# ScalarE's Silu in place of Sigmoid and a product, in the shared units of a small mixture-of-experts layer

## The chip, the cores and the metric

The kernel runs on one core of a Trainium2 chip. The metric is the device time of one launch in microseconds (us), the median of several runs. The core has five engines, each with its own queue, which run in parallel and wait for each other through semaphores: TensorE (PE, matrix products into PSUM; its weight loads are shown apart as PEld), VectorE (DVE, elementwise work and reductions), ScalarE (ACT, functions by table, copies), GpSimd (POOL) and SyncE (SP, which here only issues DMAs).

## What is computed

The input x has 16 sequences of 256 tokens with 256 features. Two stages run on it, both as a residual. The first is a product with a 256x256 weight, modulated for each sequence. The second is a layer with one shared part and eight experts, of which a router picks two for each token:

```python
def _L1_cond_ref(x, t_emb, router_w, router_t_w, router_bias, sw1, sw3, sw2, rw1, rw2):
    x_flat = x.reshape(N, C)                                   # 4096 tokens, 256 features
    shared_out = einsum('nh,dh->nd', silu(x_flat @ sw1.T) * (x_flat @ sw3.T), sw2)   # 512 hidden
    s = sigmoid(x_flat @ router_w.T + t_bias_flat)
    _, topk_idx = top_k(s + router_bias, 2)
    combine = ...                                              # the two gates of a token, normalised
    H = gelu(einsum('nd,ehd->enh', x_flat, rw1))               # 8 experts, 128 hidden each
    O = einsum('enh,edh->end', H, rw2)
    routed_out = einsum('end,ne->nd', O, combine)
    return (shared_out + routed_out) / 3
```

For the shared part write a = x·sw1ᵀ and b = x·sw3ᵀ; what is needed is silu(a)·b, where silu(a) = a·sigmoid(a). Every matrix product is made of three TensorE products, since each operand is split into a high part and a low remainder.

## The kernel before

Tokens are taken in 8 chunks of 512, with features on the partitions. The hidden layer is cut into 12 units of 128: units 0 to 3 are the shared part (SU = 4), units 4 to 11 are the experts. Each unit has a first layer (x2 times its weights, into one of four PSUM banks `first_ps`; a shared unit takes two banks, a and b), a nonlinear step and a second layer that adds into `out_ps`. For one shared unit u the work goes like this:

- TensorE computes a, signals `a_done[u]`, then b, and signals `b_done[u]` (`first_layer`).
- ScalarE applies Sigmoid to a and writes `nonlin` (L473, signal `nonlin_done`).
- VectorE multiplies `nonlin` by a, still in its PSUM bank (L662, signal `silu_done`), and then by b (L674, signal `hid_done`); the result is `hid`.
- ScalarE copies `hid` into its rounded high part `hid_hi` (L485), GpSimd subtracts that for the low part `hid_lo` (L796), and TensorE multiplies both by the second layer's weights (`second_layer`), three units later (LAG = 3).

An expert's unit is alike with Gelu on ScalarE (L477) and one product on VectorE (L674), by `comb_b`, the token's gate for that expert, which comes back by DMA from the routing.

A bank of `first_ps` is used again after four blocks. `bank_free` holds TensorE back until its old content has been read: for an a block until `silu_done[u]`, for a b block until `hid_done`, for an expert until `nonlin_done`. So block 4 (a of unit 2) waits for unit 0, and block 8 (the first expert, unit 4) waits for the a block of unit 2.

Each engine's order is written out by hand: `first_chunk` for chunk 0, `chunk` for the others (a loop over chunks 1 to 6, then chunk 7 by itself). Within them the next chunk is prepared: its modulation, its logits, and its router scores, which are two small Sigmoid calls on ScalarE (`router_score`, L458 and L459). In the first chunk ScalarE also splits weights between the nonlinear steps (L463, L467). VectorE's `ranks` and `gates` turn the scores into gates.

ScalarE holds one set of functions at a time. Where the next function is not in the set that is loaded, the compiler puts an ACT_TABLE_LOAD into ScalarE's queue ahead of it; it is not in the source. The lines below are those of the kernel before.

Of the kernel before, what the change touches and what calls it, by code (L numbers as in the profile page):

```python
# [7 lines left out]
ALU = mybir.AluOpType  # L8
ACT = mybir.ActivationFunctionType
# [14 lines left out]
SU = HS // P  # L24
U = SU + E
RING = 4
WARM = 19
MOD_AT = 5
BANKS = 4
# [23 lines left out]
def cond_resid_kernel(nc, x, w0, small, w1, w2, out):  # L53
# [6 lines left out]
    with ExitStack() as ctx:  # L60
        def sb(name, shape, dt=F32):
            return ctx.enter_context(nc.sbuf_tensor(name, shape, dt))

        def psum(name, shape):
            return ctx.enter_context(nc.psum_tensor(name, shape, F32))

        def sem(name):
            return ctx.enter_context(nc.semaphore(name))

        def sems(name, n):  # L70
            return [sem(f"{name}{j}") for j in range(n)]
# [48 lines left out]
        nonlin = sb("nonlin", [P, RING, T])  # L120
# [7 lines left out]
        first_ps = [psum(f"first_ps{j}", [P, T]) for j in range(BANKS)]  # L128
# [40 lines left out]
        comb_b_in = sems("comb_b_in", E // 2)  # L169
        a_done, b_done = sems("a_done", SU), sems("b_done", SU)  # L170
        h_done = sems("h_done", E)
        silu_done = sems("silu_done", SU)

        nonlin_done, hid_done = sems("nonlin_done", RING), sems("hid_done", RING)
        hi_done, lo_done = sems("hi_done", RING), sems("lo_done", RING)
# [11 lines left out]
        def turn(u, k):  # L187

            return k * (U // RING) + u // RING + 1
# [56 lines left out]
        def _(pe):  # L246
# [89 lines left out]
            def bank_free(m, k, first):  # L336

                n = m - BANKS
                if n < 0:
                    if first:  # L340
                        return
                    n, k = n + 2 * SU + E, k - 1
                u = n // 2 if n < 2 * SU else n - SU
                if n >= 2 * SU:
                    pe.wait_ge(nonlin_done[u % RING], turn(u, k))
                elif n % 2:
                    pe.wait_ge(hid_done[u % RING], turn(u, k))
                else:
                    pe.wait_ge(silu_done[u], k + 1)

            def first_layer(u, k, par, first):
                if first and 0 < u < SU and (2 * u * P) % W1C == 0:
                    pe.wait_ge(w1_lo_done[2 * u * P // W1C], 1)
                if first and u >= SU and (u + SU) * P % W1C == 0:
                    pe.wait_ge(w1_lo_done[(u + SU) * P // W1C], 1)
                if u == 0:
                    bank_free(0, k, first)
                    bank_free(1, k, first)
                    first_blocks([0, 1], k, par, [a_done[0], b_done[0]], first)
                elif u < SU:  # L360
                    bank_free(2 * u, k, first)
                    first_blocks([2 * u], k, par, [a_done[u]], first)
                    bank_free(2 * u + 1, k, first)
                    first_blocks([2 * u + 1], k, par, [b_done[u]], first)
                else:
                    bank_free(SU + u, k, first)
                    first_blocks([SU + u], k, par, [h_done[u - SU]], first)
# [68 lines left out]
        def _(act):  # L436
# [32 lines left out]
            def nonlinear(u, k):  # L469
                r = u % RING  # L470
                if u < SU:
                    act.wait_ge(a_done[u], k + 1)
                    nc.scalar.activation(nonlin[:, r, :], first_ps[2 * u % BANKS][:],  # L473
                                         ACT.Sigmoid).then_inc(nonlin_done[r], 1)
                else:
                    act.wait_ge(h_done[u - SU], k + 1)
                    nc.scalar.activation(nonlin[:, r, :], first_ps[(SU + u) % BANKS][:],  # L477
                                         ACT.Gelu).then_inc(nonlin_done[r], 1)
# [8 lines left out]
            def first_chunk():  # L487
                x2_split(0, 0)
                w1_split(1)
                nc.scalar.activation(score[:, 0, 0:1], comb_pad[:, 0, 0:1], ACT.Sigmoid)  # L490
                w2_split(0)
                nonlinear(0, 0)
                w1_split(2)
                nonlinear(1, 0)
                hidden_hi(0, 0, True)
                router_score(0)
                w2_split(1)
                hidden_hi(1, 0, True)
                nonlinear(2, 0)
                nonlinear(3, 0)  # L500
                scaled_hi(1, 1)
                hidden_hi(2, 0, True)
                w1_split(3)
                hidden_hi(3, 0, True)
                nonlinear(SU, 0)
                for u in range(SU + 1, U):
                    nonlinear(u, 0)
                    if u == MOD_AT + 3:
                        router_score(1)
                    hidden_hi(u - 1, 0, True)  # L510
                    if u == MOD_AT + 2:
                        w2_split(2)
                    if u == MOD_AT + 4:
                        x2_split(1, 1)
# [41 lines left out]
        def _(dve):  # L556
            V = nc.vector
# [99 lines left out]
            def hidden(u, k, first):  # L657
                r = u % RING
                if u < SU:

                    dve.wait_ge(nonlin_done[r], turn(u, k))
                    V.tensor_tensor(nonlin[:, r, :], nonlin[:, r, :], first_ps[2 * u % BANKS][:],  # L662
                                    ALU.mult).then_inc(silu_done[u], 1)
                    dve.wait_ge(b_done[u], k + 1)
                    dve.wait_ge(silu_done[u], k + 1)
                    factor, value = nonlin[:, r, :], first_ps[(2 * u + 1) % BANKS][:]
                else:

                    dve.wait_ge(comb_b_in[(u - SU) // 2], 16 * (k + 1))
                    dve.wait_ge(nonlin_done[r], turn(u, k))  # L670
                    factor, value = nonlin[:, r, :], comb_b[:, u - SU, :]
                if u >= RING or not first:
                    dve.wait_ge(lo_done[r], turn(u, k) - 1)
                V.tensor_tensor(hid[:, r, :], factor, value, ALU.mult).then_inc(hid_done[r], 1)  # L674
# [12 lines left out]
            def first_chunk():  # L687
                w1_low(1)
                hidden(0, 0, True)
                dve.wait_ge(tb_mm, 1)  # L690
                V.tensor_copy(tb_all[:], tb_ps).then_inc(tb_all_done, 1)
                dve.wait_ge(tb_all_done, 1)
                logits(0)
                hidden(1, 0, True)
                ranks(0)
                hidden(2, 0, True)
                gates(0, True)
                hidden(3, 0, True)
                scaled_lo(1, 1)
                for u in range(SU, U):  # L700
                    hidden(u, 0, True)
                    if u == MOD_AT:
                        residual(1, 1)
                        logits(1)
                    if u == MOD_AT + 2:
                        ranks(1)
                    if u == MOD_AT + 3:
                        gates(1, False)
                    if u == MOD_AT + 4:
                        x2_low(1, 1)  # L710
# [73 lines left out]
            r = (U - 1) % RING  # L784
# [99 lines left out]
```

## Time and profile before

| | |
|---|---|
| median of 3 runs | 355.7 us (355.68 to 355.81) |
| the profiled execution | 356.06 us |
| its span, first to last instruction | 354.3 us |
| TensorE busy | 349.1 us, 99% |
| VectorE busy | 193.7 us, 55% |
| ScalarE busy | 163.7 us, 46% |
| GpSimd busy | 143.1 us, 40% |

The span is what the trace covers; 1.76 us of the profiled execution lie outside it. Busy shares say how full an engine is, not which one sets the end: for that one looks at who waits for whom. An engine that sits idle costs time only where the engine that sets the end waits for it. The granted TensorE clock was 1.00 throughout.

### The profile page before, as it was taken

Reading aid. Unit: us, or ns where it says so; the run is one execution under the profiler, and the core shown is the slowest. Engines: PE = TensorE matmul, PEld = TensorE weight load, DVE = VectorE, ACT = ScalarE, POOL = GpSimd, SP = SyncE. Lnnn points to the kernel's source line nnn. Section 1 sums busy time; section 2 is a strip of 40 time slices with the busy share of each in tenths; the row PEclk is TensorE's granted clock in tenths of the full one; section 3 lists DMA queues with packets and bytes.
Section 4 is the critical chain, followed back from the end, with each engine's and each line's share of the span. In section 5 each row is a group of like instructions: output and inputs, shape, how many; then the busy total and the mean of one; then the engine's idle time right before and its main releaser. Section 6 shows DMA issues by size and latency. Waiting matters only on the chain.

```text
span 354.3 us, 4674 instructions
## 1 busy us (share of the span) xinstructions
PE 349.1 (99%) x1601; PEld 278.6 (79%) x1601; DVE 193.7 (55%) x418; ACT 163.7 (46%) x286; POOL 143.1 (40%) x108
## 2 busy tenths in 40 slices
PE   8999999999999999999999999999999999999996
PEld 8688788788887888878887788878888788888884
DVE  5796397664455645556455572655625665243223
ACT  4864566344614546154371454615444245515331
POOL 1596554235512444125531344413553144513541
PEclk9999999999999999999999999999999999999999
DMA  7806117103410043100431013310311103301001
GB/s 254 329 1 228 71 33 266 61 0 121 145 62 32 4 154 142 59 0 24 156 118 59 0 68 112 118 59 0 116 64 59 59 0 120 110 10 62 0 0 60
DMA packets 9453, 29.55 MB, mean 83 GB/s; under 512 B 1376, under 2 KB 2016, under 8 KB 9440
## 3 DMA queue, kind: packets, MB, share of 16 engines
q1 hardware_dynamic: 9152, 29.23, 22.8%
q10 hardware_dynamic: 288, 0.16, 0.1%
q8 instruction: 6, 0.10, 0.1%
q14 instruction: 7, 0.06, 0.0%
HBM read 25.07 MB, written 4.33 MB: 83 GB/s over the span
## 4 chain that ended last, share of the span: by engine, by line
PE 96%; DMA 1%; DVE 1%; ACT 0%; SPq 0%; issue 0%; DVEq 0%; ACTq 0%
PE first_ps L249 17%; PE first_ps L250 17%; PE first_ps L254 17%; PE out_ps L249 13%; PE out_ps L254 13%; PE out_ps L250 13%; PE x_ps L250 2%; PE x_ps L254 2%; PE x_ps L249 2%; PE x_ps L311 1%; DMA x_sb<-in_x_dram 1%; ACT xs_hi L440 0%; DVE x L583 0%; DVE xs_lo L561 0%; ACT x_hi L454 0%
## 5 line engine op out<-in xcount | busy, mean ns | idle before, releaser
L796 POOL TENSOR_TENSOR hid_lo<-hid,hid_hi 128x512 fp32r<-128x512 f32 x95 | 127.9, 1349 | 193.0 <-ACT hid_hi L485 193.0
L249 PE MATMUL first_ps<-x_hi,w_hi 128*128 128x512 f32 x256 | 101.7, 397 | 0.8 <-ACT x_hi L454 0.8
L250 PE MATMUL first_ps<-x_hi,w_lo 128*128 128x512 f32 x256 | 101.1, 395 | 0.0
L254 PE MATMUL first_ps<-x_lo,w_hi 128*128 128x512 f32 x256 | 98.5, 395 | 0.0
L674 DVE TENSOR_TENSOR hid<-nonlin,comb_b 128x512 f32<-128x512 f32 x64 | 45.1, 709 | 87.4 <-ACT nonlin L477 72.6
L477 ACT ACTIVATE nonlin<-first_ps 128x512 f32<-128x512 f32 x64 | 38.1, 597 | 89.9 <-PE first_ps L254 89.9
L249 PE MATMUL out_ps<-hid_hi,w_hi 128*128 128x512 f32 x192 | 76.4, 398 | 0.0
L250 PE MATMUL out_ps<-hid_hi,w_lo 128*128 128x512 f32 x192 | 75.9, 395 | 0.0
L254 PE MATMUL out_ps<-hid_lo,w_hi 128*128 128x512 f32 x192 | 75.8, 395 | 0.0
L485 ACT ACTIVATE hid_hi<-hid 128x512 fp32r<-128x512 f32 x96 | 59.9, 624 | 13.2 <-DVE hid L674 13.0
L249 PEld LDWEIGHTS first_ps<-x_hi,w_hi 128*128 128x128 f32 x256 | 48.0, 188 | 13.3 <-issue 1.4
L254 PEld LDWEIGHTS first_ps<-x_lo,w_hi 128*128 128x128 f32 x256 | 48.0, 188 | 11.5
L250 PEld LDWEIGHTS first_ps<-x_hi,w_lo 128*128 128x128 f32 x256 | 48.1, 188 | 11.5
L473 ACT ACTIVATE nonlin<-first_ps 128x512 f32<-128x512 f32 x32 | 19.0, 596 | 73.4 <-PE first_ps L254 73.3
L254 PEld LDWEIGHTS out_ps<-hid_lo,w_hi 128*128 128x128 f32 x192 | 36.2, 188 | 9.0
L249 PEld LDWEIGHTS out_ps<-hid_hi,w_hi 128*128 128x128 f32 x192 | 36.0, 188 | 9.1 <-issue 0.2
L250 PEld LDWEIGHTS out_ps<-hid_hi,w_lo 128*128 128x128 f32 x192 | 36.1, 188 | 8.6
L662 DVE TENSOR_TENSOR nonlin<-nonlin,first_ps 128x512 f32<-128x512 f32 x32 | 22.0, 686 | 21.5 <-ACT nonlin L473 21.4
L561 DVE SCALAR_TENSOR_TENSOR xs_lo<-x_sb,ys,xs_hi 128x256 fp32r<-128x256 f32 x32 | 18.3, 624 | 10.1 <-ACT xs_hi L440 10.1
L674 DVE TENSOR_TENSOR hid<-nonlin,first_ps 128x512 f32<-128x512 f32 x32 | 22.0, 689 | 3.0
L684 DVE SCALAR_TENSOR_TENSOR out_sb<-out_ps,x 128x512 f32<-128x512 f32 (+1 forms) x17 | 10.5, 655 | 15.4 <-PE out_ps L254 15.4
L591 DVE TENSOR_TENSOR x_lo<-x,x_hi 128x512 fp32r<-128x512 f32 x16 | 17.1, 1099 | 0.0
(82 smaller groups left out, 216.6 us busy)
## 6 DMA issues: line engine op xcount, KB each, us to landing
comb_b<-comb_rows SPq DMA_DIRECT2D x32, 512.0 KB, 3.8
x_sb<-in_x_dram SPq DMA_DIRECT2D x7, 512.0 KB, 4.9
out_dram<-out_sb SPq DMA_DIRECT2D x7, 512.0 KB, 2.6
w_sb<-in_w_dram SPq DMA_DIRECT2D x6, 512.0 KB, 9.9
w_sb<-in_w_dram SPq DMA_DIRECT2D x3, 256.0 KB, 5.1
x_sb<-in_x_dram SPq DMA_DIRECT2D x2, 256.0 KB, 3.7
comb_rows<-combT SPq DMA_DIRECT2D x32, 4.0 KB
out_dram<-out_sb SPq DMA_DIRECT2D x1, 256.0 KB, 2.0
```

Of the source, the lines that this page charges most:

```text
L249: nc.tensor.matmul(out_ap, hi_l, hi_r, start=start, stop=False)
L250: nc.tensor.matmul(out_ap, lo_l, hi_r, start=False, stop=False)
L254: return nc.tensor.matmul(out_ap, hi_l, lo_r, start=False, stop=stop)
L473: nc.scalar.activation(nonlin[:, r, :], first_ps[2 * u % BANKS][:], ACT.Sigmoid).then_inc(nonlin_done[r], 1)
L477: nc.scalar.activation(nonlin[:, r, :], first_ps[(SU + u) % BANKS][:], ACT.Gelu).then_inc(nonlin_done[r], 1)
L485: nc.scalar.activation(hid_hi[:, r, :], hid[:, r, :], ACT.Copy).then_inc(hi_done[r], 1)
L561: return V.scalar_tensor_tensor(out=xs_lo[:, c, toks], in0=x_sb[par][:, c, toks], scalar=ys[:, c, bass.ds(k * BC + b, 1)], in1=f32(xs_hi[: ...
L591: V.tensor_tensor(x2_lo[par][:, c], x2[par][:, c], f32(x2_hi[par][:, c]), ALU.subtract).then_inc(x2_lo_done[c], 1)
L662: V.tensor_tensor(nonlin[:, r, :], nonlin[:, r, :], first_ps[2 * u % BANKS][:], ALU.mult).then_inc(silu_done[u], 1)
L674: V.tensor_tensor(hid[:, r, :], factor, value, ALU.mult).then_inc(hid_done[r], 1)
L684: V.scalar_tensor_tensor(out=out_sb[:, o, toks], in0=out_ps[o][:, toks], scalar=OUT_SCALE, in1=x2[par][:, o, toks], op0=ALU.mult, op1=ALU. ...
L796: G.tensor_tensor(hid_lo[:, r, :], hid[:, r, :], f32(hid_hi[:, r, :]), ALU.subtract).then_inc(lo_done[r], 1)
```

## The change

ScalarE applies Silu instead of Sigmoid to a, so `nonlin` holds silu(a). VectorE's product by a (L662) goes, with its semaphore `silu_done`, and its product by b takes `nonlin` as it comes from ScalarE. TensorE's wait for the bank of an a block is now on `nonlin_done`, the same signal as for an expert. The orders written by hand stay.

```diff
--- before.py
+++ after.py
@@ -169,7 +169,6 @@
         comb_b_in = sems("comb_b_in", E // 2)
         a_done, b_done = sems("a_done", SU), sems("b_done", SU)
         h_done = sems("h_done", E)
-        silu_done = sems("silu_done", SU)
 
         nonlin_done, hid_done = sems("nonlin_done", RING), sems("hid_done", RING)
         hi_done, lo_done = sems("hi_done", RING), sems("lo_done", RING)
@@ -341,12 +340,10 @@
                         return
                     n, k = n + 2 * SU + E, k - 1
                 u = n // 2 if n < 2 * SU else n - SU
-                if n >= 2 * SU:
-                    pe.wait_ge(nonlin_done[u % RING], turn(u, k))
-                elif n % 2:
+                if n < 2 * SU and n % 2:
                     pe.wait_ge(hid_done[u % RING], turn(u, k))
                 else:
-                    pe.wait_ge(silu_done[u], k + 1)
+                    pe.wait_ge(nonlin_done[u % RING], turn(u, k))
 
             def first_layer(u, k, par, first):
                 if first and 0 < u < SU and (2 * u * P) % W1C == 0:
@@ -471,7 +468,7 @@
                 if u < SU:
                     act.wait_ge(a_done[u], k + 1)
                     nc.scalar.activation(nonlin[:, r, :], first_ps[2 * u % BANKS][:],
-                                         ACT.Sigmoid).then_inc(nonlin_done[r], 1)
+                                         ACT.Silu).then_inc(nonlin_done[r], 1)
                 else:
                     act.wait_ge(h_done[u - SU], k + 1)
                     nc.scalar.activation(nonlin[:, r, :], first_ps[(SU + u) % BANKS][:],
@@ -659,10 +656,7 @@
                 if u < SU:
 
                     dve.wait_ge(nonlin_done[r], turn(u, k))
-                    V.tensor_tensor(nonlin[:, r, :], nonlin[:, r, :], first_ps[2 * u % BANKS][:],
-                                    ALU.mult).then_inc(silu_done[u], 1)
                     dve.wait_ge(b_done[u], k + 1)
-                    dve.wait_ge(silu_done[u], k + 1)
                     factor, value = nonlin[:, r, :], first_ps[(2 * u + 1) % BANKS][:]
                 else:
```

What the diff does not show is what the compiler makes of ScalarE's queue. Here is ScalarE in the first chunk, from the first nonlinear step to those of units 2 and 3. Before (`nonlin` are the Sigmoid calls, `w_hi` are weight splits, `x_ps<-lg` and `score<-lg` are the router's Sigmoid calls):

```order
L473 ACTIVATE nonlin<-first_ps 128x512
L467 ACTIVATE w_hi<-w_sb 128x1024
L473 ACTIVATE nonlin<-first_ps 128x512
L485 ACTIVATE hid_hi<-hid 128x512
L458 ACTIVATE x_ps<-lg 128x32
L459 ACTIVATE score<-lg 128x32
L463 ACTIVATE w_hi<-w_sb 128x1024
L485 ACTIVATE hid_hi<-hid 128x512
L473 ACTIVATE nonlin<-first_ps 128x512 x2
```

Now:

```order
L470 ACT_TABLE_LOAD
L470 ACTIVATE nonlin<-first_ps 128x512
L464 ACTIVATE w_hi<-w_sb 128x1024
L470 ACTIVATE nonlin<-first_ps 128x512
L482 ACTIVATE hid_hi<-hid 128x512
L455 ACT_TABLE_LOAD
L455 ACTIVATE x_ps<-lg 128x32
L456 ACTIVATE score<-lg 128x32
L460 ACTIVATE w_hi<-w_sb 128x1024
L482 ACTIVATE hid_hi<-hid 128x512
L470 ACT_TABLE_LOAD
L470 ACTIVATE nonlin<-first_ps 128x512 x2
```

Three table loads are new: one ahead of unit 0, one ahead of the scores and one ahead of unit 2. The set that is loaded for Silu is not the one that is loaded for Sigmoid.

ScalarE in a chunk of the loop, around the router's scores (`hid_hi` is the high part of unit 2, the last `nonlin` is the first expert). Before:

```order
L485 ACTIVATE hid_hi<-hid 128x512
L458 ACTIVATE x_ps<-lg 128x32
L459 ACTIVATE score<-lg 128x32
L477 ACT_TABLE_LOAD
L477 ACTIVATE nonlin<-first_ps 128x512
```

Now:

```order
L482 ACTIVATE hid_hi<-hid 128x512
L455 ACT_TABLE_LOAD
L455 ACTIVATE x_ps<-lg 128x32
L456 ACTIVATE score<-lg 128x32
L474 ACT_TABLE_LOAD
L474 ACTIVATE nonlin<-first_ps 128x512
```

One more load stands ahead of the scores. The load at the chunk's start (ahead of unit 0) stands in both, as does the one ahead of Gelu. Over the whole run the loads go from 19 to 28: three more in the first chunk and one in each of the six chunks of the loop; chunk 7 has no scores to prepare and keeps its two.

TensorE in the first chunk, at the first block that uses a bank again (block 4, the a block of unit 2). Before:

```order
L250 MATMUL first_ps<-x_hi,w_lo 128x512
L254 MATMUL first_ps<-x_lo,w_hi 128x512
L249 MATMUL first_ps<-x_hi,w_hi 128x512 [waits silu_done0,w1_lo_done1]
L250 MATMUL first_ps<-x_hi,w_lo 128x512
L254 MATMUL first_ps<-x_lo,w_hi 128x512
L249 MATMUL first_ps<-x_hi,w_hi 128x512
```

Now:

```order
L249 MATMUL first_ps<-x_hi,w_lo 128x512
L253 MATMUL first_ps<-x_lo,w_hi 128x512
L248 MATMUL first_ps<-x_hi,w_hi 128x512 [waits nonlin_done0,w1_lo_done1]
L249 MATMUL first_ps<-x_hi,w_lo 128x512
L253 MATMUL first_ps<-x_lo,w_hi 128x512
L248 MATMUL first_ps<-x_hi,w_hi 128x512
```

TensorE's instructions and their order stay; the wait on a's bank names another signal. VectorE loses 32 products, 4 in each chunk, and keeps the order of the rest.

## Rows read from the trace of the kernel before

**Rows 1.** The page's first part: busy us (share of the span) xinstructions of each engine

```profile
span 354.3 us, 4674 instructions
...
PE 349.1 (99%) x1601; PEld 278.6 (79%) x1601; DVE 193.7 (55%) x418; ACT 163.7 (46%) x286; POOL 143.1 (40%) x108
```

**Rows 2.** Stretches of the span: busy us (x instructions) of each engine, clock, DMA

```profile
0.00:10.85 10.85, 8.91 (x43) 7.80 (x44) 6.54 (x22) 5.18 (x10) 3.01 (x8) 1.00 0.79 285
10.85:351.00 340.15, 340.15 (x1558) 270.78 (x1558) 186.39 (x396) 158.51 (x276) 140.07 (x101) 1.00 0.21 76
...
20.46:23.26 2.80, 2.80 (x13) 2.25 (x12) 2.59 (x8) 2.04 (x5) 2.80 (x3) 1.00 0.00 0
346.65:350.62 3.97, 3.97 (x19) 3.19 (x17) 1.87 (x3) 0.63 (x1) 1.32 (x1) 1.00 0.01 2
```

**Rows 3.** Everything that TensorE waited for in the span: total us, times, longest

```profile
PE first_ps L418 <- POOL hid_lo L826: 1.1, 1, 1.1
PE first_ps L249 <- ACT x_hi L454: 0.8, 1, 0.8
```

**Rows 4.** Groups by line: xcount | busy us, mean ns of one | idle before, releaser

```profile
L662 DVE TENSOR_TENSOR nonlin<-nonlin,first_ps 128x512 f32<-128x512 f32 x32 | 22.0, 686 | 21.5 <-ACT nonlin L473 21.4
L473 ACT ACTIVATE nonlin<-first_ps 128x512 f32<-128x512 f32 x32 | 19.0, 596 | 73.4 <-PE first_ps L254 73.3
...
L477 ACT ACT_TABLE_LOAD x9 | 11.5, 1283 | 0.2
```

**Rows 5.** ScalarE in order of time, first chunk: start us, us, operation [idle before <-releaser]

```profile
13.95 1.04 ACT L463 ACTIVATE w_hi<-w_sb 128x1024 fp32r<-128x1024 f32 x1
14.90 0.58 ACT L473 ACTIVATE nonlin<-first_ps 128x512 f32<-128x512 f32 x1
15.38 1.05 ACT L467 ACTIVATE w_hi<-w_sb 128x1024 fp32r<-128x1024 f32 x1
...
17.03 0.63 ACT L485 ACTIVATE hid_hi<-hid 128x512 fp32r<-128x512 f32 x1
18.79 0.20 ACT L458 ACTIVATE x_ps<-lg 128x32 f32<-128x32 f32 x1 [1.13 <-DVE lg L603]
18.93 0.21 ACT L459 ACTIVATE score<-lg 128x32 f32<-128x32 f32 x1
...
27.22 0.63 ACT L485 ACTIVATE hid_hi<-hid 128x512 fp32r<-128x512 f32 x1 [1.50 <-DVE hid L674]
27.87 1.28 ACT L477 ACT_TABLE_LOAD   x1
29.16 1.09 ACT L477 ACTIVATE nonlin<-first_ps 128x512 f32<-128x512 f32 x2
```

**Rows 6.** TensorE's weight loads in order of time, first chunk

```profile
17.43 0.19 PEld L249 LDWEIGHTS first_ps<-x_hi,w_hi 128*128 128x128 f32 x1
...
24.43 0.19 PEld L249 LDWEIGHTS first_ps<-x_hi,w_hi 128*128 128x128 f32 x1
...
37.37 0.38 PEld L311 LDWEIGHTS x_ps<-x,small_sb 128*32 128x32 f32 x16 [0.37 <-issue]
```

**Rows 7.** VectorE in order of time, first chunk

```profile
16.30 0.69 DVE L674 TENSOR_TENSOR hid<-nonlin,first_ps 128x512 f32<-128x512 f32 x1
...
18.57 0.19 DVE L603 TENSOR_TENSOR lg<-x_ps,tb_all 128x32 f32<-128x32 f32 x1
...
32.62 1.29 DVE L674 TENSOR_TENSOR hid<-nonlin,comb_b 128x512 f32<-128x512 f32 x2 [2.81 <-DMA comb_b<-comb_rows]
33.83 1.66 DVE L583 SCALAR_TENSOR_TENSOR x<-x_ps,demod,x_sb 128x256 f32<-128x256 f32 x4
```

**Rows 8.** ScalarE in order of time, second chunk, around the router's scores

```profile
69.58 0.22 ACT L459 ACTIVATE score<-lg 128x32 f32<-128x32 f32 x1
69.81 1.28 ACT L477 ACT_TABLE_LOAD   x1
72.64 0.60 ACT L477 ACTIVATE nonlin<-first_ps 128x512 f32<-128x512 f32 x1 [1.54 <-PE first_ps L254]
```

## Prediction

> **What bounds the kernel now.** I began with the busy shares on the profile's first part. TensorE is busy for 349.1 us of a span of 354.3, VectorE for 193.7 and ScalarE for 163.7 [rows 1]. A busy share alone doesn't prove a bound, so next come the stretches and TensorE's waits. From 10.85 to 351.00 us TensorE is busy for 340.15 of 340.15 us [rows 2], and the list of everything it waited for has two entries, 1.1 and 0.8 us [rows 3]; both come before 10.85, ahead of the first nonlinear step at 14.90 [rows 5]. Since the ends of matmuls are modelled, a short wait could hide under a busy row. The step from one product to the next speaks against that: 2.80 us for 12 steps at the start of the span and 3.97 us for 17 near the end [rows 2], that is 0.2333 and 0.2335 us (the counts in the rows include products that reach over an edge). So between 10.85 and 351 us TensorE alone sets the end. A change on the other engines can't shorten that stretch; it can only lengthen it, by making TensorE wait. The question is thus not what VectorE saves but whether ScalarE or VectorE becomes late anywhere.
>
> **What goes.** VectorE's 32 products by a, 686 ns each, together 22.0 us [rows 4]. Nothing in TensorE's list waits for VectorE [rows 3], so their price on the path is nothing now, and taking them away brings nothing: 0 us. VectorE's next work is then either earlier or waits for ScalarE instead.
>
> **What is exchanged.** 32 Sigmoid calls of 596 ns [rows 4] become 32 Silu calls on tiles of the same size. No row of before shows Silu. The nearest rows for one 128x512 operation on ScalarE give 0.58 us (Sigmoid behind other work) and 0.63 us (the copy into the high part); the farthest that I let count is 1.04 us, a copy of twice the width [rows 5]. I take 0.58, the row of the same place and source.
>
> **What is added.** ScalarE's queue has nine more table loads, 9 x 1.283 = 11.5 us. For one load the trace has all edges: the copy at 27.22 ends at 27.85, the load starts at 27.87 and lasts 1.28, and Gelu starts at 29.16 [rows 5]. So a load takes 1.31 us from the end of what came before to the start of what follows. Without it the following operation would have started about 0.09 us before that end, as the nonlinear step at 14.90 does behind the copy that ends at 14.99 [rows 5]. Each new load is worth 1.31 + 0.09 = 1.40 us of ScalarE's time.
>
> At this place the Trainium skill speaks against the change. Here nine loads with 1283 ns each have only 0.2 us of idle time in front of them in all [rows 4], and the operation behind the load at 27.87 begins at its end. The page "ScalarE: Activation LUTs" (What ACT_TABLE_LOAD costs) puts a switch at about 1283 ns plus a drain of about 1380 ns, 2.66 us in all. The load agrees with the trace to the nanosecond; a separate drain of that length doesn't show in it. If each switch did cost 2.66 us, by this estimate of the page's figures block 8 of the first chunk (below) would come 3 x 1.38 - 0.55 = 3.6 us late, and the time would be 359.3 us.
>
> **Where the loads lie: the first chunk.** Three of the nine come between 15 and 24 us, where ScalarE has hardly any idle time, so I walk through its queue with durations from [rows 5].
> - The weight split at 13.95 ends at 14.99. First load until 16.29; Silu of unit 0 from 16.30 to 16.88. Before, Sigmoid ended at 15.48.
> - Next weight split 16.78 to 17.83, Silu of unit 1 17.73 to 18.32, high part of unit 0 18.22 to 18.85.
> - Second load 18.87 to 20.15. VectorE's product for unit 0 starts at 16.91 instead of 16.30, which moves the logits' last step from 18.57 to 19.18 [rows 7], so they are ready at 19.37 and the scores wait for the load alone: they run from 20.16 to 20.51, instead of 18.79 to 19.14.
> - Weight split 20.41 to 21.46, high part of unit 1 21.36 to 21.99, third load 22.01 to 23.29, Silu of unit 2 23.30 to 23.88.
>
> Who waits: TensorE, for the banks of a. Its weight load for block 4 starts at 17.43 and for block 8 at 24.43 [rows 6]; they need units 0 and 2, at 16.88 and 23.88. Both margins are 0.55 us. In between, b's banks come from VectorE's product by b, which ends at 17.60 for unit 0, against block 5, six steps of 0.2335 us (1.40 us) behind block 4, whose weight load so starts at 18.83. With one product less on VectorE this margin of 1.2 us hardly differs from that of before, whose product at 16.30 ended at 16.99. So the loads cost TensorE 0 us here, on margins of 0.55 us.
>
> What is queued behind the late scores: VectorE's ranks and gates, the DMA of the gates, and the first expert's product, which now waits for that DMA until 32.62 [rows 7]. The scores are 1.36 us later, so this product starts at 33.98 at the latest. Then two products (1.29 us) and the four pieces of the residual (1.66 us) [rows 7] end at 36.93, before TensorE's router takes their result at 37.37 [rows 6]. Cost 0 us, margin 0.44 at the worst. The high part of unit 0 ends at 18.85 instead of 17.66. The second layer takes it four blocks behind block 4, at 17.43 + 4 x 1.40 = 23.03, which leaves 4.2 us for the low part on GpSimd. GpSimd's and SP's queues keep their order and move with what they wait for.
>
> **In the loop.** Each of chunks 1 to 6 gets a load ahead of its scores. In the second chunk the scores end at 69.80, Gelu's load runs until 71.09 and ScalarE then sits idle for 1.54 us until the first expert's block is done, at 72.64 [rows 8]. The new load moves this by 1.40 us, so Gelu still starts on time, by 0.14 us; and were it late, its unit's second layer is three units away. The scores are ready at about 71.2, before VectorE looks at them, behind the expert's product that needs Gelu. Cost 0 us. Here Silu also shortens the way from a to `hid` by one product of 0.69 us, for which nobody waits.
>
> **The sum** against the profiled execution: 356.06 + 0 (products) + 0 (Silu) + 0 (loads) = 356.06. The runs' median is 355.70, 0.36 below that execution (span 354.3 and 1.76 outside it), so the forecast is 355.7 us.
>
> **The rivals.**
> 1. *Slower: a switch of tables is dearer than its row.* The place is block 8 in the first chunk, behind three loads. It decides once the three loads together exceed what I took by 0.55 us, 0.18 us for each. If ScalarE had to stand still at each switch for as long again as the load lasts, 1.28 us, block 4 would come 1.28 - 0.55 = 0.73 us late and block 8 in all 3 x 1.28 - 0.55 = 3.3 us; TensorE doesn't catch up, so 359.0 us. For it: margins of 0.55 us are thin, and ScalarE is packed there. Against it: the edges of the load in [rows 5] and the 0.2 us in [rows 4]. Chance 0.05.
> 2. *Slower: Silu is longer than Sigmoid.* With 0.63 us the three Silus in front of block 8 take 0.15 us of the 0.55: no change. With 1.04 us they take 1.38: block 8 is 0.83 us late, 356.5 us. Chance of a time beyond 0.2%: 0.06.
> 3. *Faster: VectorE's reads of PSUM slow TensorE, and there are 32 fewer.* VectorE is busy for 92% of the first of the two stretches above and for 47% of the second, and the step is 0.2333 against 0.2335 us [rows 2]: no sign of it. Were the whole difference at stake on 1558 products, it would be 0.3 us: 355.4 us. A gain beyond 0.2% needs a stall that the trace doesn't show. Chance 0.04.
> 4. *The change doesn't do what it says*, because the set that holds Silu also serves the scores or Gelu and fewer loads come: then ScalarE has more room and the time is 355.7 us all the same. It lies within my forecast.
>
> **How the numbers follow.** A measurement of this kernel can tell about 0.2% (0.7 us) from no change. No change: 1 - 0.05 - 0.06 - 0.04 = 0.85, which includes small stalls of up to 0.7 us. Slower 0.11, faster 0.04. The range goes from 355.4 (rival 3) to 356.5 (rival 2's bound); it leaves out rival 1, a part of rivals 2 and 3, and odd cases, some 0.12 in all.
>
> **What would show it.** In the profile after, TensorE's busy time stays at 349.1 us and its waits are the same two entries; VectorE falls to about 193.7 - 22.0 = 171.7 us; ScalarE rises to about 163.7 + 11.5 = 175.2 us, with 28 loads of 1283 ns; Silu's row shows about 0.58 to 0.60 us; Silu of unit 2 ends near 23.9 us, before TensorE's weight load at 24.43. I am wrong if a wait of TensorE for `nonlin` stands at block 4 or 8 (rivals 1 and 2), or if the steps of TensorE change where nobody waits.

## The result and the profile after

The changed kernel takes 358.07 us (median of 6 runs, 357.79 to 358.34), the kernel before 355.78 us (6 runs, 355.68 to 355.91). The ratio is 1.0058 with a 95% interval of 1.0046 to 1.0071: slower by 2.3 us. The forecast was 355.7 us, and the range ended at 356.5. In the experiments below, single runs of several kernels, that of before too, lie some 1 to 4 us above the rest, which widens the intervals.

The first part of the page of the changed kernel answers to [rows 1]:

```profile
span 355.8 us, 4651 instructions
...
PE 348.8 (98%) x1601; PEld 278.2 (78%) x1601; DVE 174.4 (49%) x386; ACT 175.6 (49%) x295; POOL 141.6 (40%) x108
```

VectorE fell by 193.7 - 174.4 = 19.3 us and ScalarE rose by 175.6 - 163.7 = 11.9 us, yet TensorE's busy time is the same within 0.3 us. VectorE's fall is 2.7 us less than the 22.0 us of its products; where these come from is seen below. So the loss is idle time of TensorE, and its waits say where. The changed kernel's list of everything TensorE waited for (total us, times, longest), beside [rows 3]:

```profile
PE x_ps L253 <- DVE xs_lo L558: 1.7, 1, 1.7
PE first_ps L415 <- POOL hid_lo L820: 1.1, 1, 1.1
PE first_ps L248 <- ACT x_hi L451: 0.9, 1, 0.9
```

The last two are the old ones; the first is new, a single wait of 1.7 us for `xs_lo`. `xs_lo` is the low part of the next chunk's scaled input, which VectorE computes in the first chunk, in four pieces of 128x256, for the modulation of chunk 1. No part of the prediction costs it. TensorE's products around that wait, in order of time:

```profile
30.05 0.40 PE L249 MATMUL x_ps<-xs_hi,w_lo 128*128 128x512 f32 x1
32.16 0.50 PE L253 MATMUL x_ps<-xs_lo,w_hi 128*128 128x512 f32 x1 [1.72 <-DVE xs_lo L558]
32.50 0.40 PE L248 MATMUL x_ps<-xs_hi,w_hi 128*128 128x512 f32 x1
```

From 30.05 to the next product at 32.16 pass 2.11 us instead of a step of 0.2335 [rows 2], and the step after it is 0.34: together 1.88 + 0.11 = 1.98 us lost. This execution began its first-layer products 0.42 us earlier than that of before (10.43 against 10.85 us, before anything that the change touches), so the span grew by 1.98 - 0.42 = 1.56, and the profile has 355.8 - 354.3 = 1.5. To compare times of the two traces, take 0.42 us from those of before.

Now the parts that the prediction did walk through. ScalarE in the first chunk of the changed kernel, beside [rows 5] (loads, Silu of units 0 and 2, the scores, then the high parts of units 2 and 3):

```profile
14.60 1.28 ACT L470 ACT_TABLE_LOAD   x1
15.89 0.60 ACT L470 ACTIVATE nonlin<-first_ps 128x512 f32<-128x512 f32 x1
...
18.46 1.28 ACT L455 ACT_TABLE_LOAD   x1
19.76 0.20 ACT L455 ACTIVATE x_ps<-lg 128x32 f32<-128x32 f32 x1
...
21.59 1.28 ACT L470 ACT_TABLE_LOAD   x1
22.89 1.09 ACT L470 ACTIVATE nonlin<-first_ps 128x512 f32<-128x512 f32 x2
...
25.46 0.62 ACT L482 ACTIVATE hid_hi<-hid 128x512 fp32r<-128x512 f32 x1
...
26.93 0.62 ACT L482 ACTIVATE hid_hi<-hid 128x512 fp32r<-128x512 f32 x1
```

The walk gave 16.30 for the first Silu, 20.16 for the scores, 22.01 for the third load and 23.30 for the Silu of unit 2; less 0.42 that is 15.88, 19.74, 21.59 and 22.88. The trace has 15.89, 19.76, 21.59 and 22.89. TensorE's weight loads for blocks 4 and 8 in the changed kernel, beside [rows 6], lie 0.42 us before those of the kernel before, with no wait:

```profile
17.01 0.19 PEld L248 LDWEIGHTS first_ps<-x_hi,w_hi 128*128 128x128 f32 x1
...
23.99 0.19 PEld L248 LDWEIGHTS first_ps<-x_hi,w_hi 128*128 128x128 f32 x1
```

The groups of ScalarE in the changed kernel (xcount | busy us, mean ns of one | idle before), beside [rows 4]:

```profile
L470 ACT ACTIVATE nonlin<-first_ps 128x512 f32<-128x512 f32 x32 | 19.0, 600 | 73.4 <-PE first_ps L253 73.3
...
L470 ACT ACT_TABLE_LOAD x9 | 11.5, 1283 | 0.2
L474 ACT ACT_TABLE_LOAD x9 | 11.5, 1283 | 0.2
L455 ACT ACT_TABLE_LOAD x8 | 10.3, 1283 | 0.1
```

Silu lasts 600 ns, as long as Sigmoid did. With the two loads at the start there are 28 loads of 1283 ns, and the 26 above have 0.5 us of idle time ahead of them in all. In the loop, ScalarE around the scores of the second chunk, beside [rows 8]:

```profile
72.72 1.28 ACT L474 ACT_TABLE_LOAD   x1
74.12 0.60 ACT L474 ACTIVATE nonlin<-first_ps 128x512 f32<-128x512 f32 x1
```

The second load ends at 74.00 and the first expert's Gelu starts at 74.12: the margin of 0.14 us in the prediction is 0.12.

So what made `xs_lo` late? Its four pieces on VectorE, in the changed kernel:

```profile
26.52 1.23 DVE L558 SCALAR_TENSOR_TENSOR xs_lo<-x_sb,ys,xs_hi 128x256 fp32r<-128x256 f32 x1
...
27.67 1.53 DVE L558 SCALAR_TENSOR_TENSOR xs_lo<-x_sb,ys,xs_hi 128x256 fp32r<-128x256 f32 x1
...
29.12 2.60 DVE L558 SCALAR_TENSOR_TENSOR xs_lo<-x_sb,ys,xs_hi 128x256 fp32r<-128x256 f32 x1
...
31.64 0.47 DVE L558 SCALAR_TENSOR_TENSOR xs_lo<-x_sb,ys,xs_hi 128x256 fp32r<-128x256 f32 x1
```

One piece takes 0.47 us when nothing is in its way, as the last one does. The others take 1.23, 1.53 and 2.60 us; VectorE counts as busy meanwhile, which accounts for its fall of 19.3 us instead of 22.0 (the four pieces take 5.59 us, before 2.71). Here is GpSimd at the same time (the low parts of units 2 and 3, then the low part of the last weight split):

```profile
26.16 1.31 POOL L790 TENSOR_TENSOR hid_lo<-hid,hid_hi 128x512 fp32r<-128x512 f32 x1 [0.85 <-ACT hid_hi L482]
27.63 1.29 POOL L790 TENSOR_TENSOR hid_lo<-hid,hid_hi 128x512 fp32r<-128x512 f32 x1 [0.16 <-ACT hid_hi L482]
28.87 2.56 POOL L795 TENSOR_TENSOR w_lo<-w_sb,w_hi 128x1024 fp32r<-128x1024 f32 x1
```

These operations end at 27.47, 28.92 and 31.43; the three slow pieces end at 27.75, 29.20 and 31.72. Each piece ends 0.28 or 0.29 us after a GpSimd operation. In the kernel before, VectorE's `xs_lo` and GpSimd's same three operations stood like this:

```profile
27.10 2.71 DVE L561 SCALAR_TENSOR_TENSOR xs_lo<-x_sb,ys,xs_hi 128x256 fp32r<-128x256 f32 x4
```

```profile
24.85 1.30 POOL L796 TENSOR_TENSOR hid_lo<-hid,hid_hi 128x512 fp32r<-128x512 f32 x1
27.93 1.60 POOL L796 TENSOR_TENSOR hid_lo<-hid,hid_hi 128x512 fp32r<-128x512 f32 x1 [1.78 <-ACT hid_hi L485]
29.48 2.59 POOL L801 TENSOR_TENSOR w_lo<-w_sb,w_hi 128x1024 fp32r<-128x1024 f32 x1
```

Three pieces went through at 0.48 us each, between 27.10 and 28.37: the gap that GpSimd had after its first subtraction lasted from 26.15 to 27.93, and the third piece had started just before its end. Only the fourth had to wait for the second subtraction. That one piece of 1.52 us could be seen ahead of time, in the line's own summary (durations in ns, min/median/max):

```profile
L561 DVE SCALAR_TENSOR_TENSOR xs_lo<-x_sb,ys,xs_hi x32: 470/474/1519, 5.8 to 268.2; 128x256 fp32r<-128x256 f32 x32
```

What closed the gap is the high part of unit 2, which GpSimd's first subtraction waits for (the experiment with an early load of Gelu's table tests this). Before, on ScalarE:

```profile
24.15 0.62 ACT L485 ACTIVATE hid_hi<-hid 128x512 fp32r<-128x512 f32 x1
```

In the changed kernel it starts at 25.46, with the 0.42 us of shift 1.73 us later, while the high part of unit 3 at 26.93 is only 0.13 us later than [rows 5] have it at 27.22. The two low parts and the weight split thus stand almost back to back from 26.16 to 31.43, and VectorE's pieces fall between them. After each GpSimd operation one piece gets in, and then the next GpSimd operation goes first again.

Not every VectorE instruction is held up this way. Unit 2's product by b, which reads one input from SBUF and one from PSUM, ran wholly inside another of GpSimd's weight splits in the changed kernel (22.90 to 25.31), at 0.69 us, the duration that the kernel before has for it:

```profile
23.52 0.69 DVE L668 TENSOR_TENSOR hid<-nonlin,first_ps 128x512 f32<-128x512 f32 x1 [0.91 <-ACT nonlin L470]
```

```profile
22.90 2.41 POOL L799 TENSOR_TENSOR w_lo<-w_sb,w_hi 128x1024 fp32r<-128x1024 f32 x1
```

The Trainium skill has the rule, on the page "SBUF — State Buffer" (Who interferes with whom): a VectorE instruction with two SBUF inputs contends with a GpSimd instruction that reads SBUF, since its second input comes through the read interface that both share, and whichever comes second waits for the whole of the other. The pieces of `xs_lo` have two SBUF inputs (`x_sb` and `xs_hi`), and the ends above agree.

### The profile page after: what moved, and what is told of

Same layout as the page of the kernel before. It is cut to its first block, busy times and chain, and to the rows that moved or that the text cites. A ratio compares the mean times of both kernels' runs of the same rounds, so it can differ in the third digit from the quotient of the medians.

```text
span 355.8 us, 4651 instructions
## 1 busy us (share of the span) xinstructions
PE 348.8 (98%) x1601; PEld 278.2 (78%) x1601; DVE 174.4 (49%) x386; ACT 175.6 (49%) x295; POOL 141.6 (40%) x108
## 4 chain that ended last, share of the span: by engine, by line
PE 90%; ACT 5%; DVE 2%; DMA 1%; issue 1%; SPq 0%; DVEq 0%; ACTq 0%
PE first_ps L248 16%; PE first_ps L249 15%; PE first_ps L253 15%; PE out_ps L248 12%; PE out_ps L253 12%; PE out_ps L249 12%; PE x_ps L253 2%; PE x_ps L249 2%; PE x_ps L248 2%; DVE xs_lo L558 1%; DMA x_sb<-in_x_dram 1%; PE x_ps L310 1%; ACT w_hi L464 1%; ACT xs_hi L437 1%; ACT nonlin L470 1%; ACT hid_hi L482 1%
## 5 line engine op out<-in xcount | busy, mean ns | idle before, releaser
L790 POOL TENSOR_TENSOR hid_lo<-hid,hid_hi 128x512 fp32r<-128x512 f32 x95 | 126.5, 1334 | 195.9 <-ACT hid_hi L482 195.9
L558 DVE SCALAR_TENSOR_TENSOR xs_lo<-x_sb,ys,xs_hi 128x256 fp32r<-128x256 f32 x32 | 21.1, 714 | 9.9 <-ACT xs_hi L437 9.9
L580 DVE SCALAR_TENSOR_TENSOR x<-x_ps,demod,x_sb 128x256 f32<-128x256 f32 x32 | 13.3, 477 | 5.2 <-PE x_ps L253 5.2
```

The source lines that it names most:

```text
L558: return V.scalar_tensor_tensor(out=xs_lo[:, c, toks], in0=x_sb[par][:, c, toks], scalar=ys[:, c, bass.ds(k * BC + b, 1)], in1=f32(xs_hi[: ...
L580: op = V.scalar_tensor_tensor(out=x2[par][:, o, toks], in0=x2_ps[o][:, toks], scalar=demod[:, o, bass.ds(k * BC + b, 1)], in1=x_sb[par][:, ...
L790: G.tensor_tensor(hid_lo[:, r, :], hid[:, r, :], f32(hid_hi[:, r, :]), ALU.subtract).then_inc(lo_done[r], 1)
```

## The experiments

Two theories were put against each other. *Collision*: `xs_lo` is late because its pieces queue behind GpSimd's subtractions. *Lateness*: ScalarE's loads make the first chunk late as a whole, and `xs_lo` is only the place where it shows. Medians are given with that of the kernel before from runs on the same chip. The ratios in brackets, with their intervals, are not the quotients of the two medians.

**Where the loss is.** Silu only in chunks 1 to 7, and Silu only in the first chunk. The edits to the kernel before (the same choice stands at VectorE's product by a and at TensorE's wait for the bank):

```diff
-                                         ACT.Sigmoid).then_inc(nonlin_done[r], 1)
+                                         ACT.Sigmoid if first else ACT.Silu).then_inc(nonlin_done[r], 1)
```

```diff
-                                         ACT.Sigmoid).then_inc(nonlin_done[r], 1)
+                                         ACT.Sigmoid if not first else ACT.Silu).then_inc(nonlin_done[r], 1)
```

> Sigmoid and two products in the first chunk as before, Silu and one product in chunks 1 to 7: 6 loads more than before, all in the loop. Collision theory: the loop hides them, TensorE's waits are those of the kernel before, the span is that of before, 355.7 to 356.0 us. Rival (the loads in the loop cost something too): 356.2 us or more, with waits of TensorE in the loop. What lies outside the span (1.76 us before, 2.0 us in the changed kernel) tells whether it comes with the Silu set as such: then 2.0 us here too.

> Silu and one product in the first chunk alone, Sigmoid and two products in chunks 1 to 7: 3 loads more than before, all in the first chunk. Collision theory and lateness theory both: the whole loss is here, 357.8 to 358.3 us, with TensorE's wait of 1.7 us for xs_lo. Rival (the loop bears a part): 357 us or less.

Silu in the loop: 356.01 us against 356.00 (ratio 1.0007, 0.9986 to 1.0027), and TensorE's list has the two entries of the kernel before alone (1.1 us each). Silu in the first chunk alone: 357.75 against 356.00 (1.0061, 1.0033 to 1.0090), with the wait of TensorE:

```profile
PE x_ps L254 <- DVE xs_lo L563: 1.7, 1, 1.7
```

The six loads in the loop cost nothing that these runs can tell (the interval leaves room for 0.27%, about 1 us). The first chunk holds the new wait and 1.75 of the changed kernel's 2.3 us; of the rest, some 0.2 us can be time outside the span (last paragraph below), and 0.3 us is left open.

**Is it the collision?** In the changed kernel, GpSimd's split of the last weights waits until `xs_lo` is done:

```diff
                 low(3, 0)
+                pool.wait_ge(xs_lo_done, 2 * KC)
                 w1_low(3)
```

> The changed kernel with one wait more: in the first chunk GpSimd starts the low part of the last weight split (128x1024) only when VectorE has finished the low part of the next chunk's scaled input (xs_lo). Collision theory: xs_lo is slow in the changed kernel because each of its four pieces queues behind a GpSimd subtraction that runs at that moment; the last piece, 2.60 us there, falls to about 0.5 us, TensorE's wait of 1.7 us for it goes to 0.2 us or less, and the time is 355.8 to 356.3 us. Lateness theory (ScalarE's three new loads make the first chunk late, and xs_lo is only where it shows): xs_lo stays slow or another wait takes its place, 357.8 to 358.3 us.

356.06 us against 356.00 (1.0003, 0.9985 to 1.0022): the loss is gone with ScalarE as late as ever (the high part of unit 2 starts 15.02 us after TensorE's first product of the first layer, 15.03 in the changed kernel and 13.30 before). TensorE's list has its two old entries alone. VectorE's four pieces and GpSimd:

```profile
27.31 3.48 DVE L558 SCALAR_TENSOR_TENSOR xs_lo<-x_sb,ys,xs_hi 128x256 fp32r<-128x256 f32 x4
```

```profile
26.95 1.30 POOL L790 TENSOR_TENSOR hid_lo<-hid,hid_hi 128x512 fp32r<-128x512 f32 x1 [0.84 <-ACT hid_hi L482]
28.42 1.29 POOL L790 TENSOR_TENSOR hid_lo<-hid,hid_hi 128x512 fp32r<-128x512 f32 x1 [0.17 <-ACT hid_hi L482]
30.86 2.40 POOL L795 TENSOR_TENSOR w_lo<-w_sb,w_hi 128x1024 fp32r<-128x1024 f32 x1 [1.15 <-DVE xs_lo L558]
```

The pieces that followed the low part of unit 3 ran free, and the split came behind them.

With the low part of unit 3 put off as well (`pool.wait_ge(xs_lo_done, 2 * KC)` one line higher):

> As the changed kernel, but both GpSimd operations that follow the low part of unit 2 in the first chunk (the low part of unit 3 and the low part of the last weight split) start only when xs_lo is done. Collision theory: only the first of xs_lo's four pieces still meets a GpSimd operation (1.2 us), the other three take 0.5 us each, so xs_lo takes 2.6 to 2.9 us from start to end instead of 5.59 (3.48 where only the split waited); no wait of TensorE for it; 355.8 to 356.3 us. Lateness theory: 357.8 us or more.

356.20 us against 356.00 (1.0004, 0.9993 to 1.0014), with no wait of TensorE for `xs_lo`. One GpSimd operation is left in the way of `xs_lo`, where the run above had two and the changed kernel three:

```profile
27.13 2.41 DVE L558 SCALAR_TENSOR_TENSOR xs_lo<-x_sb,ys,xs_hi 128x256 fp32r<-128x256 f32 x4
```

So 5.59, 3.48 and 2.41 us with three, two and one collision. The expected 2.6 to 2.9 was a little high.

**Is it GpSimd's reading?** In the changed kernel the last split's low part is only filled with zeros:

```diff
-                w1_low(3)
+                pool.wait_ge(w1_hi_done[3], 1)
+                G.memset(f32(w1_lo[:, 3]), 0.0).then_inc(w1_lo_done[3], 1)
```

> The changed kernel, but where GpSimd subtracts for the low part of the last weight split it only writes zeros to it (128x1024): the low part of the weights of the last four experts is left out. GpSimd is then busy at the same moment with an operation that writes SBUF and reads nothing. If VectorE is blocked by GpSimd's reads of SBUF: the pieces of xs_lo that start during the zeroing take 0.5 us, TensorE waits 0.2 us or less, 355.8 to 356.3 us. If any GpSimd work blocks them: a piece lasts until the zeroing ends, that is 0.8 us or more beyond its own 0.47. Lateness theory: 357.8 us.

356.33 us against 356.00 (1.0000, 0.9974 to 1.0025), with no wait of TensorE for `xs_lo`. The last two pieces of `xs_lo`, and GpSimd's zeroing:

```profile
29.75 0.47 DVE L558 SCALAR_TENSOR_TENSOR xs_lo<-x_sb,ys,xs_hi 128x256 fp32r<-128x256 f32 x1
...
30.15 0.47 DVE L558 SCALAR_TENSOR_TENSOR xs_lo<-x_sb,ys,xs_hi 128x256 fp32r<-128x256 f32 x1
```

```profile
29.49 0.96 POOL L810 MEMSET w_lo<- 128x1024 f32 x1
```

Both pieces start and one of them ends while GpSimd writes zeros (29.49 to 30.45), at 0.47 us each. This operation, which writes SBUF and reads nothing, didn't hold them up.

**Without Silu.** The kernel before, with GpSimd's split ahead of the low part of unit 3:

```diff
                 low(2, 0)
-                low(3, 0)
                 w1_low(3)
+                low(3, 0)
```

> The kernel before (Sigmoid and two products, no new load) with GpSimd's order in the first chunk turned at one place: the low part of the last weight split goes ahead of the low part of unit 3. Nothing on ScalarE or VectorE changes. Collision theory: GpSimd's 2.4 us operation now runs when VectorE reaches xs_lo, a piece of xs_lo takes 1.5 to 2.6 us instead of 0.5, TensorE waits 1 to 2 us for it, 356.8 to 357.8 us. Lateness theory: ScalarE has no load more, so 355.7 to 355.9 us.

356.54 us against 356.00 (1.0007, 0.9988 to 1.0025): that lies between the two expected ranges, and the time alone doesn't decide it. The trace shows the mechanism and a smaller price than expected. VectorE's four pieces and GpSimd:

```profile
27.10 3.92 DVE L561 SCALAR_TENSOR_TENSOR xs_lo<-x_sb,ys,xs_hi 128x256 fp32r<-128x256 f32 x4
```

```profile
26.09 2.40 POOL L801 TENSOR_TENSOR w_lo<-w_sb,w_hi 128x1024 fp32r<-128x1024 f32 x1
28.46 1.48 POOL L796 TENSOR_TENSOR hid_lo<-hid,hid_hi 128x512 fp32r<-128x512 f32 x1
```

The first piece waited for the split (1.69 us), the second for the low part of unit 3 behind it. But nothing of GpSimd was left after 29.94, so the last two pieces ran free; I had not counted that. `xs_lo` ended at 31.02, and TensorE has one new wait, of 0.4 us, for it.

**Does lateness alone set it off?** The kernel before again, with no table load more: a one-element Gelu brings Gelu's table in ahead of ScalarE's copies for the next chunk instead of ahead of the first expert.

```diff
                 nonlinear(3, 0)
+                nc.scalar.activation(demod_tmp[:, 0, 0:1], ys[:, 0, 0:1], ACT.Gelu)
                 scaled_hi(1, 1)
```

> The kernel before, with Sigmoid and two products, and with no table load more: a one-element Gelu behind unit 3's Sigmoid in the first chunk brings Gelu's table in there instead of ahead of the first expert (27.87 us). ScalarE's copies for the next chunk and the high part of unit 2 come about 1.5 us later, as in the changed kernel; the high part of unit 3, which waits for VectorE, does not. Collision theory with its trigger (a late high part of unit 2 pushes GpSimd's three subtractions together, onto xs_lo): the first piece of xs_lo waits for the low part of unit 2, at least one more for a later subtraction, xs_lo takes 4 us or more instead of 2.71, TensorE waits 0.5 to 2 us for it, 356.5 to 358 us. If the loss needs Silu or the missing product: 355.7 to 356.2 us, with no such wait.

357.82 us against 356.12 (1.0044, 1.0018 to 1.0070): a loss of 1.7 us, as with Silu in the first chunk alone (1.75), but with Sigmoid, with both products and with 19 loads. ScalarE (the load, the high part of unit 2), GpSimd, VectorE's four pieces and TensorE's wait:

```profile
22.93 1.28 ACT L501 ACT_TABLE_LOAD   x1
...
25.94 0.62 ACT L485 ACTIVATE hid_hi<-hid 128x512 fp32r<-128x512 f32 x1
```

```profile
26.63 1.31 POOL L797 TENSOR_TENSOR hid_lo<-hid,hid_hi 128x512 fp32r<-128x512 f32 x1 [1.63 <-ACT hid_hi L485]
28.21 1.56 POOL L797 TENSOR_TENSOR hid_lo<-hid,hid_hi 128x512 fp32r<-128x512 f32 x1 [0.27 <-ACT hid_hi L485]
29.74 2.55 POOL L802 TENSOR_TENSOR w_lo<-w_sb,w_hi 128x1024 fp32r<-128x1024 f32 x1
```

```profile
27.39 5.18 DVE L562 SCALAR_TENSOR_TENSOR xs_lo<-x_sb,ys,xs_hi 128x256 fp32r<-128x256 f32 x4
```

```profile
PE x_ps L254 <- DVE xs_lo L562: 1.5, 1, 1.5
```

The high part of unit 2 is late, GpSimd's first subtraction moves from 24.85 onto `xs_lo`, and the others follow close. Silu and the missing product are not needed for the loss; a ScalarE that is late by one load at this place does it.

**Less lateness.** The changed kernel with Silu's table brought in at the start of the first chunk, by the one-element call that used to bring in Sigmoid's; without and with the wait of GpSimd's split:

```diff
-                nc.scalar.activation(score[:, 0, 0:1], comb_pad[:, 0, 0:1], ACT.Sigmoid)
+                nc.scalar.activation(score[:, 0, 0:1], comb_pad[:, 0, 0:1], ACT.Silu)
```

> The changed kernel, with ScalarE's one-element Sigmoid at the start of the first chunk (which only brings in the table) turned into a Silu: the load ahead of unit 0 goes, so ScalarE has two new loads in the first chunk instead of three and is about 1.4 us earlier there. Lateness theory: the loss falls with ScalarE's lateness, to 356.5 us or less, and the wait for xs_lo shrinks alike. Collision theory: what counts is which GpSimd operation runs when VectorE reaches a piece of xs_lo. VectorE comes to xs_lo about 1.3 us earlier too, GpSimd hardly, so pieces are still blocked until the ends of GpSimd's subtractions; a piece that starts within the 128x1024 subtraction ends about 0.5 us behind it. TensorE's wait then follows from the end of that subtraction: between 0.3 and 2 us, 356.2 to 358 us.

> The Silu brought in ahead (as in the kernel without the load ahead of unit 0) and GpSimd's last weight split waiting for xs_lo. Both theories: no wait of TensorE for xs_lo, 355.7 to 356.3 us. A time below that of the kernel before by more than 0.2% would say that TensorE has idle time that neither theory sees.

Without the wait: 356.92 us against 356.00 (1.0024, 1.0014 to 1.0033). `xs_lo` takes as long as in the changed kernel although ScalarE has a load less, and TensorE waits 0.5 us for it instead of 1.7:

```profile
25.90 5.63 DVE L558 SCALAR_TENSOR_TENSOR xs_lo<-x_sb,ys,xs_hi 128x256 fp32r<-128x256 f32 x4
```

```profile
25.54 1.29 POOL L790 TENSOR_TENSOR hid_lo<-hid,hid_hi 128x512 fp32r<-128x512 f32 x1 [0.61 <-ACT hid_hi L482]
```

TensorE waits less because both sides of the meeting come earlier. This execution began its first-layer products 0.63 us later than that of the changed kernel (11.06 against 10.43), and yet VectorE begins `xs_lo` at 25.90 instead of 26.52 and GpSimd its first subtraction at 25.54 instead of 26.16: against TensorE both are 1.25 us earlier. That GpSimd would hardly move was expected, and was wrong. The time lies in the collision's range and 0.4 us above that of lateness, of which 0.25 us is time outside the span; but the wait shrank by as much as the work on ScalarE came earlier, as lateness has it. So this run alone doesn't separate the two. Against the kernel before, the high part of unit 2 is only 0.48 us late here, while VectorE, without its products by a, begins `xs_lo` 1.41 us earlier. A late high part of unit 2 is thus not the only way into the collision; no run tests the earlier VectorE by itself.

With the wait: 356.06 us against 356.00 (1.0008, 0.9982 to 1.0033), no wait for `xs_lo`. ScalarE is as late in one as in the other (the high part of unit 2 starts 13.76 us after the first product of the first layer, 13.78 without the wait); only the last GpSimd operation is out of the way. Both executions also show TensorE waiting 0.6 to 0.7 us for a weight split ahead of the first layer, before anything that the edits touch. No version here is faster than the kernel before, as TensorE has no idle time in between to give back.

Taken together: with ScalarE late but GpSimd's operations out of the way, TensorE doesn't wait (the two runs on the collision); the collision alone, without lateness, gives a wait of 0.4 us; and a late high part of unit 2 is enough to bring the collision about. So in the changed kernel lateness sets it off, and the collision is what costs TensorE its time.

## Why the prediction was wrong

**What bounds the kernel** held: TensorE's busy time stayed, and what the span lost is one wait of TensorE.

**What goes, what is exchanged, what is added** held: VectorE's products brought nothing, Silu lasts 600 ns, and there are nine loads more of 1283 ns with no drain of their own in the rows. The Trainium skill's 2.66 us for a switch ("ScalarE: Activation LUTs", What ACT_TABLE_LOAD costs) is not borne out by this kernel: its 1283 ns are in the rows, a drain behind them is not. Rivals 1 and 2 with their places at blocks 4 and 8 didn't come about.

**Where the loads lie: the first chunk** is where it failed. On ScalarE the walk was right to 0.02 us as far as it went, up to the Silu of unit 2. The loads were put at a cost of 0 us there, since the banks came free in time, and the rest was left to the sentence "GpSimd's and SP's queues keep their order and move with what they wait for". The walk went on to the low part of unit 0 alone and never followed the high part of unit 2 behind the copies for the next chunk. That one came 1.73 us later, and the low part behind it moved onto `xs_lo`, of which the prediction says nothing, so that its 2.71 us counted as unchanged. In its place the runs show: four pieces of 0.47 us that took 5.59 us behind three GpSimd operations, and 1.98 us of TensorE's time. No semaphore ties `xs_lo` to those operations, so no wait in the code named it. Of the signs that the prediction lists, two failed: TensorE's list has a third entry, and VectorE fell to 174.4 us instead of 171.7. A smaller reading was off as well: the margin at b's bank, said to hardly differ from that of before, goes from 1.84 us (18.83 - 16.99) to 1.23; nothing hung on it.

**In the loop** held, with a margin of 0.12 us on ScalarE and the time of the kernel with Silu in the loop alone.

**The sum** and its range missed by that one term, the 0 us for the loads: 355.7 + 1.98 is 357.7. The rest up to 358.07, some 0.4 us, lies partly outside the span: 357.80 - 355.8 = 2.0 us in the profiled execution against 1.76. **The rivals** lacked this one; the slower side had a chance of 0.11, all of it on prices of ScalarE's own operations.

Taking away the first of the three loads took 1.25 of the 1.73 us away and left `xs_lo` at 5.63 us. What each of the other two adds is not separated by a run.

## What to carry to other kernels

When a change makes one engine late by a microsecond, don't stop at the semaphores: list what VectorE and GpSimd will now do at the same moment, and look for VectorE instructions with two SBUF inputs beside GpSimd instructions that read SBUF. A line whose longest instruction is three times its median, with one shape alone, was the sign here that such a meeting already takes place. Where the work on GpSimd isn't urgent, a semaphore can let VectorE's go first; here that took the loss away (356.06 against 356.00 us).

## What was not expected of the hardware

In the changed kernel the turn alternated between the two engines: after each GpSimd operation one VectorE piece went through, and the next GpSimd operation came before the next piece. So four pieces of 0.47 us took 5.59 us, about as long as three GpSimd operations of 1.31, 1.29 and 2.56 us together.

The time outside the span differs with the kernel: 1.76 to 1.79 us in the profiled executions of the kernel before, of the two that keep Sigmoid throughout and of the one with Silu in the first chunk alone, but 1.95 to 2.08 in all that have Silu in the loop. No run here tells why.
